# Attention inputs of two tiles in the two lane halves, four shifts each

### What is the reference?

```python
# x: (8, 32, 512, 512) float32; _gn: 16 groups, over two channels and all pixels
def layer0(x):                                   # on _gn(x)
    m, a = max and mean of each 2x2 block
    gate = sigmoid((m + a) * mlp_w + 2 * mlp_b)
    out = conv1x1(concat([x * gate, x], axis=1), conv_w) + conv_b      # 64 -> 32 channels
    cm, ca = max(out, channels), mean(out, channels)
    att = conv7x7(concat([cm, ca], axis=1), convout_w) + convout_b     # 2 -> 32 channels, 'SAME'
    return sigmoid(att) * out
y = x + layer0(_gn(x))
out = y + conv3x3(_gn(y), weight) + bias         # 32 -> 32 channels
```

### What does the change do?

`im` now holds two tiles at once, one in partitions 0 to 63 and the other in 64 to 127. Each has 16 rows x 4 shifts, 516 pixels wide. The 7 taps of a row are covered by two products, the second one reading the same partitions four pixels further on, with weights that are zero for the eighth shift. A step convolves one row of each strip for both tiles of a pair, in 16 calls instead of 8. The attention comes one step later, the addition two. `mixed` has twelve slots, `im` two (of a pair each), and the last two tiles no longer have spare slots of their own. VectorE adds the last eight tiles, by pairs. The distances of the store and the load of a tile become 9 and 12 steps, with 6 steps for 5 tiles.

```diff
-TAPS = TAPS_8 = IM_ROWS * TAPS_ROW
+SHIFTS = 4
+PARTS = 2
+TAPS = IM_ROWS * 2 * SHIFTS
+TAPS_8 = IM_ROWS * 2 * K7
+IMW = W + (PARTS - 1) * SHIFTS
-MRING = 10
-IMRING = 3
+MRING = 12
+IMRING = 2
-LAG_ATT = 7
+RAMP = 7
+LAG_ATT = 8
-LAG_ADD = LAG_ATT + 2
+LAG_ADD = LAG_ATT + 3
-LAG_STORE = 7
-LAG_LOAD = 10
-PACE = 5, 4
+LAG_STORE = 9
+LAG_LOAD = 12
+PACE = 6, 5
-LATE_ADDS = tuple(range(TILES - 7, TILES))
+LATE_ADDS = tuple(range(TILES - 8, TILES))
-            return ps_att if n < LAG_ATT - 1 and n % 2 else ps_mix
+            return ps_att if n < RAMP - 1 and n % 2 else ps_mix
...
-            return bass.AP(pooled_d.tensor, (k * ROWS + 2 * s) * 2 * SROW, [[SROW, 2 * IM_ROWS], [1, K7], [1, W]])
+            return bass.AP(pooled_d.tensor, (k * ROWS + 2 * s) * 2 * SROW, [[SROW, 2 * IM_ROWS], [1, SHIFTS], [1, IMW]])
...
-            return n % IMRING if n < TILES - 2 else IMRING + n - TILES + 2
+            return n // 2 % IMRING
+        def im_lanes(n):
+            return slice(n % 2 * TAPS, n % 2 * TAPS + TAPS)
...
-                if n == TILES - 1:
-
-                    sp.wait_ge(mix_done, TILES)
-                elif n == TILES - 2:
-                    sp.wait_ge(sq_done, TILES - 8)
-                elif n >= IMRING:
-                    sp.wait_ge(att_done, n - IMRING + 1)
+                if n // 2 >= IMRING:
+                    sp.wait_ge(att_done, 2 * (n // 2 - IMRING) + 2)
                 for s in range(SUB):
...
-                    sp.dma_start(im_rows(n, s), taps(n, s)).then_inc(im_in[slot], 16)
+                    sp.dma_start(im[im_lanes(n), slot, s, :], taps(n, s)).then_inc(im_in[slot], 16)
...
-                    pool.wait_ge(gated, n + 1)
+                    pool.wait_ge(gated, n // 2 * 2 + 2)
...
-                    pe.wait_ge(im_in[slot], 64 * (n // IMRING + 1 if n < TILES - 2 else 1))
+                    pe.wait_ge(im_in[slot], 128 * (n // 2 // IMRING + 1))
...
-                    for r in range(2):
+                    for part in range(PARTS):
                         for s in range(SUB):
-                            last = pe.matmul(att_banks(n)[s * C:(s + 1) * C, r, :], att_s[0:TAPS, r, :],
-                                             im_rows(n, s), start=True, stop=True)
+                            for tile in range(2):
+                                lanes = im_lanes(tile)
+                                last = pe.matmul(att_banks(n)[s * C:(s + 1) * C, tile, :], att_s[lanes, n % 2, part, :],
+                                                 im[lanes, slot, s, part * SHIFTS:part * SHIFTS + W],
+                                                 start=part == 0, stop=part == PARTS - 1)
...
-                    dve.wait_ge(tr_done, n + 1)
+                    dve.wait_ge(tr_done, n // 2 * 2 + 2)
+                    slot, row = n // 2 * 2 % MRING, n % 2 * W
+                    rows = mixed[:, slot:slot + 2, row:row + W]
                     dve.scalar_tensor_tensor(
-                        out=mixed[:, n % MRING, :], in0=mixed[:, n % MRING, :], scalar=1.0,
-                        in1=att_banks(n).rearrange("p a n -> p (a n)"), op0=ALU.mult, op1=ALU.mult,
+                        out=rows, in0=rows, scalar=1.0, in1=att_banks(n), op0=ALU.mult, op1=ALU.mult,
...
-                if n in LATE_ADDS:
-
-                    wait_y(dve, n - 1)
+                if n in LATE_ADDS and n % 2:
+
                     dve.wait_ge(gated, n + 1)
-                    dve.tensor_tensor(*y_terms(n), ALU.add).then_inc(y_late, 1)
+                    for tile in (n - 1, n):
+                        wait_y(dve, tile - 1)
+                        dve.tensor_tensor(*y_terms(tile), ALU.add).then_inc(y_late, 1)
```

More of the change, by code:

```diff
@@ L33 @@
 K7 = 7
-TAPS_ROW = 2 * K7
 IM_ROWS = K7 + 1
-TAPS = TAPS_8 = IM_ROWS * TAPS_ROW
+SHIFTS = 4
[3 more added lines that the diff above has]
+IMW = W + (PARTS - 1) * SHIFTS
 SROW = W + K7 + 1
@@ L155, in build @@
         chscale = sb("chscale", [P, 1])
+        tapscale = sb("tapscale", [P, 1])
         centre = sb("centre", [P, C])
@@ L158, in build @@
         mix_s = sb("mix_s", [P, 2, P])
-        att_w = sb("att_w", [P, 2, C])
-        att_s = sb("att_s", [P, 2, C])
+        att_w = sb("att_w", [P, 2, PARTS, C])
+        att_s = sb("att_s", [P, 2, PARTS, C])
         c3_w = sb("c3_w", [P, 3, 3, C])
@@ L181, in build @@
         xt = sb("xt", [P, XRING, N])
-        mixed = sb("mixed", [P, MRING, N])
+        arena = sb("arena", [P, MRING * N + IMRING * SUB * IMW])
+        mixed = arena[:, 0:MRING * N].rearrange("p (m n) -> p m n", m=MRING)
+        im = arena[:, MRING * N:].rearrange("p (i s w) -> p i s w", i=IMRING, s=SUB)
         hmax = sb("hmax", [P, 2, HW2])
@@ L193, in build @@
         statT = sb("statT", [STATS, 3, P])
-        im = sb("im", [P, IMRING, SUB, W])
         bnx = sb("bnx", [P, TILES, 2, 6])
@@ L201, in build @@
         ysq = sb("ysq", [P, TILES])
-        pair_sums = im[:, :, :, :].rearrange("p i s w -> p (i s) w")
+        pair_sums = arena[:, 10 * N:10 * N + VRING * W].rearrange("p (k w) -> p k w", k=VRING)
         mrow, mrow2 = vmax[:, :], hsum[:, :]
@@ L240, in build @@
         pooled_out = sems("pooled_out", 3)
-        im_in = sems("im_in", IMRING + 2)
+        im_in = sems("im_in", IMRING)
         att_done = sem("att_done")
@@ L311, in wait_y @@
                 eng.wait_ge(y_done, pool_adds(n) + 1)
-        SPARE = (TILES - 10) % MRING
         def y_terms(n):
@@ L353, in _ @@
             sp.wait_ge(zeros_set, 3)
-            for r in range(2):
-                sp.dma_start(att_w[r * TAPS_ROW:r * TAPS_ROW + K7 * TAPS_ROW, r, :], att_wt[:, :]).then_inc(att_w_in, 16)
+            for tile in range(2):
+                for r in range(2):
+                    at = TAPS * tile + 2 * SHIFTS * r
+                    sp.dma_start(att_w[at:at + 2 * K7 * SHIFTS, r, 0, :],
+                                 bass.AP(att_wt.tensor, 0, [[K7 * C, 2 * K7], [C, SHIFTS], [1, C]])).then_inc(att_w_in, 16)
+                    for e in range(K7 - SHIFTS):
+                        sp.dma_start(att_w[at + e:at + 2 * K7 * SHIFTS:SHIFTS, r, 1, :],
+                                     bass.AP(att_wt.tensor, (SHIFTS + e) * C, [[K7 * C, 2 * K7], [1, C]]))\
+                            .then_inc(att_w_in, 16)
+                sp.dma_start(tapscale[TAPS * tile:TAPS * tile + TAPS, :],
+                             bass.AP(chscale_c.tensor, 0, [[K7, 2 * IM_ROWS], [0, SHIFTS], [1, 1]])).then_inc(att_w_in, 16)
             sp.dma_start(c3b[:, :], bass.AP(c3_b.tensor, 0, [[0, SUB], [1, C], [1, 1]])).then_inc(late_in, 16)
@@ L473, in _ @@
                 pool.tensor_tensor(garg(n), garg(n), hsum[:, :], ALU.add).then_inc(garg_first, 1)
-            pool.wait_ge(att_w_in, 32)
+            pool.wait_ge(att_w_in, 16 * 2 * (2 * (1 + K7 - SHIFTS) + 1))
             pool.wait_ge(consts, 16 * SMALL_LOADS)
-            pool.tensor_scalar(att_s[:, :, :], att_w[:, :, :], chscale[:, 0:1], None, ALU.mult).then_inc(att_set, 1)
+            pool.tensor_scalar(att_s[:, :, :, :], att_w[:, :, :, :], tapscale[:, 0:1], None, ALU.mult).then_inc(att_set, 1)
             pool.wait_ge(garg_first, EARLY)
@@ L660, in _ @@
                     pe.wait_ge(x_in[slot], x_count(n))
-                    before = n if n >= LAG_ATT else n - 1
+                    before = n if n >= RAMP else n - 1
                     if before >= 1:
@@ L886, in scale @@
                 chain(dve.tensor_scalar(par[:, 5:6], par[:, 15:16], par[:, 13:14], None, ALU.mult))
-            for part in (zeros, mix_w, att_w):
-                whole = part[:, :] if len(part.shape) == 2 else part[:, :, :].rearrange("p a b -> p (a b)")
+            for whole in (zeros[:, :], mix_w[:, :, :].rearrange("p a b -> p (a b)"),
+                          att_w[:, :, :, :].rearrange("p r h o -> p (r h o)")):
                 dve.memset(whole, 0.0).then_inc(zeros_set, 1)
```

### Where does the old version spend its time?

The page is one execution under the profiler, slowest core; times in us unless marked ns, Lnnn a source line. Parts: engine busy times, 40 slices in busy tenths (PEclk is TensorE's granted clock), DMA queues, the critical chain, the costliest instruction groups (busy, mean ns, idle before and its releaser), DMA issues.

```text
span 839.7 us, 18289 instructions; the slowest of 8 cores (822.4 to 839.7 us)
## 1 busy us (share of the span) xinstructions
PE 693.1 (83%) x7372; PEld 302.9 (36%) x7372; DVE 627.3 (75%) x894; ACT 344.6 (41%) x440; POOL 257.1 (31%) x157
## 2 busy tenths in 40 slices
PE   0000088899999999999999999789999998999992
PEld 0000034444444444444444444223444443444441
DVE  5488995999999999999999999684534534444532
ACT  0000013366666666666666666562223322222221
POOL 0001630246666665666566656300000000000000
PEclk9999999999999999999999999899999999999997
DMA  8999940468999989999999998720879889677467
GB/s 253 320 327 335 332 153 16 125 186 227 279 278 273 274 239 284 274 265 289 269 282 274 272 284 206 191 80 3 253 231 312 244 273 279 186 235 176 111 136 168
DMA packets 77559, 192.98 MB, mean 230 GB/s; under 512 B 12056, under 2 KB 16408, under 8 KB 77476
## 3 DMA queue, kind: packets, MB, share of 16 engines
q1 hardware_dynamic: 69812, 187.39, 77.4%
q10 hardware_dynamic: 7664, 4.42, 1.9%
HBM read 133.52 MB, written 58.25 MB: 228 GB/s over the span
## 4 chain that ended last, share of the span: by engine, by line
PE 72%; DMA 11%; DVE 9%; issue 3%; ACT 2%; SPq 2%; POOLq 0%; POOL 0%; DVEq 0%; ACTq 0%
PE ps L754 27%; PE ps L667 12%; PE ps L685 12%; PE ps L713 12%; DMA xt<-x_dram 8%; PE ps L677 6%; DVE bnx L899 2%; PE ps L636 2%; DMA im<-pooled_scratch 2%; DVE mixed L1069 1%; SPq L350 1%; DMA mixed<-pooled_scratch 1%; DVE prod L978 1%; PE ps L695 1%; DVE mixed L903 1%
## 5 line engine op out<-in xcount | busy, mean ns | idle before, releaser
L507 POOL TENSOR_TENSOR xt<-xt,mixed 128x1024 f32<-128x1024 f32 x57 | 161.8, 2839 | 142.7 <-DVE hmax L859 135.6
L667 PE MATMUL ps<-xt,mix_s 128*128 128x512 f32 x256 | 126.3, 616 | 1.2 <-ACT mixed L576 1.2
L754 PE MATMUL ps<-xt,c_in 32*64 32x510 f32 (+1 forms) x2048 | 120.2, 591 | 7.7 <-DVE mixed L1069 3.7
L713 PE MATMUL ps<-im,att_s 112*32 112x512 f32 x992 | 121.6, 609 | 5.4 <-DMA im<-pooled_scratch 4.3
L685 PE MATMUL ps<-prod,mix_s 128*128 128x512 f32 x256 | 121.2, 596 | 3.3 <-DVE prod L978 3.2
L576 ACT ACTIVATE mixed<-ps,px 128x1024 f32<-128x1024 f32 x64 | 71.5, 1117 | 120.3 <-PE ps L685 120.3
L636 PE MATMUL ps<-zeros,ident 128*128 128x512 f32 x52 | 25.4, 634 | 107.9 <-DVE bnx L899 107.8
L899 DVE BATCH_NORM_STATS2 bnx<-xt 128x6 f32<-128x512 f32 x128 | 80.4, 682 | 28.3 <-DMA xt<-x_dram 27.8
L626 ACT ACTIVATE mixed<-ps 128x1024 f32<-128x1024 f32 x32 | 38.6, 1207 | 135.6 <-PE ps L754 135.2
L978 DVE SCALAR_TENSOR_TENSOR prod<-xt,px,ps 128x1024 f32<-128x1024 f32 x64 | 81.5, 1274 | 10.1 <-ACT ps L586 10.1
L456 POOL TENSOR_TENSOR vsum<-xt 128x512 f32<-128x512 f32 x59 | 75.8, 1285 | 38.9 <-DVE hmax L859 38.9
(11 more groups left out here) (126 smaller groups left out, 668.6 us busy)
## 6 DMA issues: line engine op xcount, KB each, us to landing
im<-pooled_scratch SPq DMA_DIRECT2D x248, 224.0 KB, 7.2
xt<-x_dram SPq DMA_DIRECT2D x103, 512.0 KB, 17.2
out_dram<-mixed SPq DMA_DIRECT2D x64, 512.0 KB, 6.8
y_scratch<-xt SPq DMA_DIRECT2D x39, 512.0 KB, 11.4
xt<-y_scratch SPq DMA_DIRECT2D x39, 512.0 KB, 7.2
pooled_scratch<-zeros ACTq DMA_DIRECT2D x8, 260.0 KB
pooled_scratch<-statT ACTq DMA_DIRECT2D x64, 32.0 KB, 7.4
mixed<-pooled_scratch SPq DMA_DIRECT2D x4, 224.0 KB, 5.1
```

What stands on the lines that cost most here:

```text
L507: pool.tensor_tensor(*y_terms(n), ALU.add).then_inc(y_done, 1)
L667: pe.matmul(mix_banks(n)[:, r, :], mix_s[:, 1, :], xt[:, slot, r * W:(r + 1) * W], start=True, stop=False)
L713: last = pe.matmul(att_banks(n)[s * C:(s + 1) * C, r, :], att_s[0:TAPS, r, :], im_rows(n, s), start=True, stop=True)
L754: return pe.matmul(ps[out_lanes, bank, :].rearrange("p (t j) -> p t j", t=2)[:, :, to], weights, operand(kind, tile, 2, row, lanes, at), s ...
```

### What were the times without the change?

| | |
|---|---|
| median of three runs | 844.69 us (843.47 to 851.7) |
| profiled execution, span of the slowest core | 839.7 us |
| spans of the eight cores | 822.4 to 839.7 us |
| PE busy | 693.1 us (83%) |
| DVE busy | 627.3 us (75%) |
| ACT busy | 344.6 us (41%) |
| POOL busy | 257.1 us (31%) |
| DMA moved | 192.98 MB, mean 230 GB/s |

### Did it help?

The edit cost 0.92% of the run time.

The changed kernel takes 848.02 us (median of 12 executions) against 844.08 us for the kernel before. The ratio is 1.0092, with a 95% interval of 1.0061 to 1.0123: 7.8 us slower, between 5.1 and 10.4. The predicted 849 us and its range hold the time; the increase is larger than the forecast one. The ratios leave out executions in which a die was slowed at a lower granted clock, so the 7.8 us are more than the difference of the two medians over all executions (3.9 us), and the second, third and fourth experiment, where almost every execution was slowed (ratios 1.023 and 1.0217 for the second and the fourth), are read only from the stages ahead of the 3x3 convolution.

What follows compares the result with a forecast made beforehand. The prediction took TensorE to bound the kernel in the loop. Its terms, 3.4 - 1.2 + 3 + 1.2, gave about +6 us, taken as +4.5, for a forecast of 849 us, 8 in 10 between 842 and 858.

Steps and rivals of the forecast that it cites:

- the sum: Whole kernel: 3.4 - 1.2 + 3 + 1.2 = about +6 us, taken as +4.5.
- TensorE bounds the loop, and fewer bytes give nothing there: Loop: TensorE's groups follow without a gap in 6.47 us; some 23 MB less transfer lies off the path.
- Twice the instructions, eight at once instead of four: Attention products in the loop: +0.06 us in each of 56 steps, +3.4 us.
- One step more without attention: One attention group moves from the loop to after the last mix; the loop loses about 1.2 us.
- The end, +3 us: End of the loop: the last pair's eight taps transfers wait for the attention of tile 59; about +3 us.
- Two additions after the last gating: Ahead of the statistics: VectorE adds the last two tiles after both are gated, one more addition, +1.2 us.
- The rival that was to make it 840 us: End: smaller transfers land early, the 7.7 us wait goes, products keep 1.85 us; about 840 us, no chance of its own.
- The rival that was to make it 858 us: Last x tile, loaded behind a blocked taps load, and paired taps could stall TensorE; about 858 us, no chance of its own.
- The discount to +4.5: Whole kernel: about +6 us taken as +4.5, since the eight products at once may cost nothing.

Runs made afterwards that it cites:

- the second: Changed kernel with the taps of tiles 60 and 61 in a place of their own and those of 62 and 63 moved up behind them; ratio 1.023.
- third: Changed kernel with the two idle products two tiles earlier; last attention to first 3x3 product 12.19 us instead of 13.60.
- fourth experiment: Changed kernel with bank alternation one tile earlier, last taps in places of their own and idle products two tiles earlier; ratio 1.0217, end 38.1 us.

### Why the time came out within the range, and the increase larger than the sum

The main cause of the 7.8 us: the end of the loop, from the last mix to the first product of the 3x3 convolution, became 7.1 us longer (43.8 instead of 36.7, the sums of two medians over eight cores). Three places account for 5.7 of them: the first attention group in a step without a mix waits for its PSUM banks, the taps of the last tiles wait for a ring of two pairs, and idle products (with zeros, to keep TensorE busy) stand ahead of a small product of the statistics. With all three put right the end took 38.1 us. With the first steps mended as well, the kernel took 841.17 us beside 841.50 for the kernel before.

- **TensorE bounds the loop, and fewer bytes give nothing there.** Right. With 24.75 MB less (the forecast was 23, for 248 transfers; all 256 became smaller) the DMA engines were busy 78% instead of 98% of a stretch of the loop, transfers landed in about half the time, and a step still took 6.49 us against 6.47. Only small stalls went: the span from the first attention to the last mix ranged from 362.28 to 365.12 us over the cores, and is 357.09 on all eight now.
- **Twice the instructions, eight at once instead of four, at +0.06 us a step, +3.4 in all.** Right in kind, too large. The forecast set 1.98 us of another stage's products beside 1.92 of the attention; the changed attention group itself takes 1.95. The chain of waits shows 1.88 instead of 1.85 us, and (357.09 / 55) - (362.28 / 56) = 0.023 us a step, 1.3 in all. The Trainium skill ("TensorE: Matmul & The Clock Gate", Part 3, "Measured speedup vs the span model") gives packed products the time of one plus some 4 ns for each further one; here 16 further instructions cost 0.03 us, about 2 ns each, half of that.
- **One step more without attention at about 5.2 us, so -1.2.** The size was off. The added step took 5.84 us, and against a step of 6.47 that gives -0.6. The first steps are short because the mix alternates between two bank pairs; the added one no longer did, and TensorE waited 1.19 us in it for ScalarE to empty the pair (an activation of 1.12 us). With the alternation kept two tiles longer the first steps fell from 47.18 to 46.02 us.
- **The end, +3 us, by taps that wait for the ring of two pairs.** The mechanism is there but is not the only one, and +4.1 was measured. The forecast put the wait at the last pair (tiles 62 and 63); it was longest at the pair before (tile 60), 2.1 to 3.6 us on the eight cores. The step that failed was to take the added group as one more of the old kind, with no term for it or for its banks. The constant that lets the attention alternate between bank pairs stayed at the tile that came first after the step of the last mix under the old lag. Under the new lag the group one tile earlier comes first. It had to wait 3.57 us, on every core alike, until VectorE had made the statistics of the last tile (two reductions of 1.2 us) and then gated the tile before. Moving that constant by one tile took 3.5 us off this stage, and the ratio to the kernel before came out at 1.0051 instead of 1.0092. Giving the taps of tiles 60 and 61 a place of their own, with the last pair moved up behind them, took 2.9 us off with the bank wait still there. In the run with all three edits this stage fell by 4.4: each delay hides a part of the other, since both hold the same chain.
- **Two additions after the last gating, +1.2 us.** Right: 2.48 us where 1.22 stood. But +3.0 us was measured from the last attention to the first 3x3 product, and the prediction had nothing for the rest. TensorE's idle products wait for the squares of the last tiles. With additions in pairs the last square but one comes late, and the small product behind them started 4.38 us after the start of the additions. With the idle products two tiles earlier this part fell from 13.6 to 12.2 us.
- **The rival that was to make it 840 us** (smaller transfers end a 7.7 us wait at the end). In the kernel before TensorE's waits for taps after the last mix add up to 5.9 us on the core from which the forecast read its rows, and to 2.7 to 7.7 on the eight cores. Taps transfers did land in half the time, but the eight transfers of a pair waited for their release by the ring of two pairs and were then issued one behind the other: for tile 60, 8.0 us from the first issue to the last landing on core 5.
- **The rival that was to make it 858 us** (the last x tile and the paired taps stall TensorE). It did not come: 357.09 us in the loop on all eight cores leaves no room for a stall.
- **The sum.** Forecast +6, taken as +4.5; measured 1.3 - 0.6 + 4.1 + 3.0 = +7.8 by the stages. That this is the measured 7.8 to the tenth is chance: taken as a whole, the stretch from the first gate to the first 3x3 product rose by 6.9 us (441.2 to 448.1, medians over the cores). That 848.02 us lies so near the predicted 849 is luck too: the forecast added +4.5 to 844.69 us, while the ratio of 1.0092 puts the kernel before at about 840. The discount to +4.5 had only the price of the packed products for a reason, and ran against the larger terms that were missed. The remaining 1.4 us of the end with all three mended is close to the 1.26 us of the second addition; no run takes that addition out.

### What carries over to other kernels?

When a pipeline is made deeper, list every constant that was counted in steps from its end or its start: bank alternation, ring size, the place of idle work. Those that keep their number while the lag moves turn into waits outside the steady loop, where no average shows them. Taking load off a resource that no wait in the chain names gives no time back, however busy it was. Cut the trace of each core at the same few events: with cores that start 12 us apart, that shows 1 us where the spans show nothing.

### What did the runs show of the hardware?

In the changed kernel the wait of 3.57 us also cost clock. The attention group behind it took 3.67 us on core 7 instead of 1.95, and the granted clock of that stretch was 0.50, the lower of the two levels (1.2 of 2.4 GHz); before it TensorE had been busy 3.03 of 6.50 us:

```profile
core 7: us, PE busy (x) PEld busy (x) DVE busy (x) ACT busy (x) POOL busy (x), PEclk, DMA share, GB/s
529.40:535.90 6.50, 3.03 (x42) 1.37 (x41) 4.15 (x5) 3.62 (x6) 0.00 (x0) 0.88 0.37 103
536.00:539.70 3.70, 3.70 (x33) 0.83 (x33) 0.00 (x0) 0.00 (x0) 3.62 (x2) 0.50 0.44 119
```

With the alternation one tile earlier the clock of this stretch stayed at 1.00 on core 5 (TensorE busy 7.51 of 8.90 us). The Trainium skill ("TensorE: Matmul & The Clock Gate", Part 1) says that idleness halves TensorE's clock until it has been busy again; the trace agrees with its 0.50 on core 7, though on core 2 the group behind the same wait took 1.95 us. On the other cores it took 2.7 to 3.7 us, and groups behind later waits were slowed as well. Counted over the nine groups from the end of the last mix on, the time above 1.95 us a group is 1.6 to 3.4 us on the cores of the changed kernel (median 3.2). It is nothing on seven of the eight cores with the alternation one tile earlier (1.6 on the other), and 1.5 in the median with the last taps in places of their own. In the kernel before, whose eight groups take 1.92 us each at full clock, it is 0 to 4.4 us (median 1.6). So the lower clock is a part of what the waits at the end cost. How much of the 3.5 and 2.9 us it makes was not measured by itself, since a slowed group can lie behind another wait.

Products that run eight at once, each on its own part of TensorE's array, took nearly the same time as half as many that run four at once: 32 instructions in 1.88 us and 16 in 1.85.
